# Scores of two attention head groups inside the first FFN's last steps, three score banks, and the last group's end inside the second FFN

### Which function is being tuned?

```python
x = x + mamba_layers(_layernorm(x))          # 2 layers, 512 tokens, width 128
x = x + ffn(_layernorm(x))                   # 8 experts, top 2
x = x + attention(_layernorm(x))             # 16 heads of 8, tril, ALiBi bias
x = x + ffn(_layernorm(x))                   # the same FFN again

def attention(x):                            # x is (8, 512, 128), one sequence a core
    k, q, v = split(x @ W_kqv + b_kqv)
    attn = einsum('bqhd,bkhd->bhqk', q, k) / sqrt(D)
    bias = where(j > i, NEG_INF, slopes[:, None, None] * tril(rel))
    attn = softmax(attn + bias)
    return einsum('bhqk,bkhd->bqhd', attn, v) @ W_proj + b_proj

def ffn(x):
    logits = x @ Ws + bs; topk_w, topk_idx = top_k(logits, 2); topk_w = softmax(topk_w)
    combine = sum(one_hot(topk_idx, E) * topk_w, axis=1)
    h = silu(x @ Wg[e]) * (x @ Wu[e]);  return sum_e (h @ Wd[e]) * combine[:, e]
```

### Which lines change?

The scores and maxima of the first two head groups (8 tasks, EARLY) are issued inside the last four steps of the first FFN's second chunk, two a step, in one bank of their own; for those steps (from BESIDE on) the gate products have one bank instead of two. Units -2 and -1 are gone, and unit 0 follows the FFN. From then on the scores rotate over three banks, not two. The first group's maxima, its shifted queries and the first chunk's values are made at step 9 of that FFN; the second chunk's projections move one to two units later, and VectorE takes over the last part of four of them from GpSimd. The product with the values has no bank of its own any more but shares the scratch bank s2. The last group's two products with the values, its transposition and normalisation are issued behind steps 0 and 1 of the second FFN. The diff leaves out the tables of ScalarE and GpSimd, which move in the same way, and a few names.

```diff
--- before.py
+++ after.py
 G4 = HEADS // GROUPS
 VG = CH * GROUPS
 NEG = -1e30
+BESIDE = CH * FP - 5
 SCORES = [(v, g, qbs) for v in range(VG) for qbs in (((0, 1),) if v < GROUPS else ((2,), (3,))) for g in (2, 3, 0, 1)]
 FIRST_SCORE = [sum(task[0] < v for task in SCORES) for v in range(VG + 1)]
 ROUNDS = [(v, r) for v in range(VG) for r in range(v // GROUPS + 1)]
 FIRST_ROUND = [sum(task[0] < v for task in ROUNDS) for v in range(VG + 1)]
+EARLY = FIRST_SCORE[2]
+MIXED_FROM = FP - EARLY // 2
 
 
 def offsets(**widths):
         ("m", 3): ((0, "pe_out", 2), (4, "pe_fx", 0), (5, "pe_logits", 0), (6, "pe_ct", 0),),
         ("f", 0): ((0, "pe_out", 3), (3, "pe_fx", 1), (4, "pe_logits", 1), (6, "pe_ct", 1),),
         ("f", 1): ((2, "pe_yt", 0), (4, "pe_ax", 0), (5, "pe_qk", 0, 0), (5, "pe_qk", 0, 1), (6, "pe_qk", 0, 2),
-                   (7, "pe_qk", 0, 3), (7, "pe_qk", 0, 4), (8, "pe_qk", 0, 5), (9, "pe_qk", 0, 6),
-                   (9, "pe_qk", 0, 7),),
-        ("a", -2): ((0, "pe_v", 0), (1, "pe_yt", 1),),
-        ("a", -1): ((-0.5, "pe_rt", 0), (1, "pe_ax", 1), (2, "pe_qk", 1, 0), (3, "pe_qk", 1, 1),),
-        ("a", 0): ((1, "pe_qk", 1, 2), (1, "pe_rt", 1), (3, "pe_qk", 1, 3),),
-        ("a", 1): ((0, "pe_pv", 0), (1, "pe_qk", 1, 4), (1, "pe_rt", 2), (2, "pe_tr", 0), (3, "pe_qk", 1, 5),),
-        ("a", 2): ((0, "pe_pv", 1), (1, "pe_qk", 1, 6), (1, "pe_rt", 3), (2, "pe_v", 1), (2, "pe_tr", 1),
+                   (6, "pe_qk", 0, 3), (7, "pe_qk", 0, 4), (7, "pe_qk", 0, 5), (8, "pe_qk", 0, 6),
+                   (8, "pe_qk", 0, 7), (9, "pe_rt", 0), (9, "pe_v", 0),),
+        ("a", 0): ((0, "pe_rt", 1), (1, "pe_yt", 1),),
+        ("a", 1): ((0, "pe_ax", 1), (0, "pe_pv", 0), (1, "pe_rt", 2), (1, "pe_qk", 1, 0), (1, "pe_qk", 1, 1),
+                   (2, "pe_tr", 0), (2, "pe_qk", 1, 2), (3, "pe_qk", 1, 3),),
+        ("a", 2): ((0, "pe_pv", 1), (1, "pe_rt", 3), (1, "pe_qk", 1, 4), (2, "pe_tr", 1), (3, "pe_qk", 1, 5),),
+        ("a", 3): ((0, "pe_pv", 2), (1, "pe_rt", 4), (1, "pe_qk", 1, 6), (2, "pe_tr", 2), (2, "pe_v", 1),
                    (3, "pe_qk", 1, 7),),
-        ("a", 3): ((0, "pe_pv", 2), (1, "pe_rt", 4), (2, "pe_tr", 2),),
-        ("a", 4): ((0, "pe_pv", 3), (1, "pe_rt", 5), (2, "pe_tr", 3), (3, "pe_pv", 4),),
-        ("a", 5): ((0, "pe_yq", 0), (1, "pe_pv", 5), (1, "pe_rt", 6), (2, "pe_ao", 0), (3, "pe_tr", 4),
-                   (3, "pe_pv", 6),),
-        ("a", 6): ((1, "pe_pv", 7), (1, "pe_rt", 7), (1, "pe_fx", 2), (2, "pe_logits", 2), (3, "pe_tr", 5),
-                   (3, "pe_pv", 8),),
-        ("a", 7): ((1, "pe_pv", 9), (1, "pe_ct", 2), (3, "pe_tr", 6), (3, "pe_pv", 10),),
-        ("f", 2): ((1, "pe_yq", 1), (2, "pe_ao", 1), (4, "pe_fx", 3), (5, "pe_logits", 3), (7, "pe_ct", 3),),
+        ("a", 4): ((0, "pe_pv", 3), (1, "pe_rt", 5), (2, "pe_tr", 3), (3, "pe_yq", 0),),
+        ("a", 5): ((0, "pe_ao", 0), (1, "pe_rt", 6), (1, "pe_pv", 4), (1, "pe_pv", 5), (2, "pe_tr", 4),
+                   (3, "pe_fx", 2),),
+        ("a", 6): ((0, "pe_logits", 2), (1, "pe_rt", 7), (1, "pe_pv", 6), (1, "pe_pv", 7), (2, "pe_tr", 5),
+                   (3, "pe_ct", 2),),
+        ("a", 7): ((1, "pe_pv", 8), (1, "pe_pv", 9), (2, "pe_tr", 6),),
+        ("f", 2): ((0, "pe_pv", 10), (0, "pe_pv", 11), (1, "pe_tr", 7), (2, "pe_yq", 1), (3, "pe_ao", 1),
+                   (5, "pe_fx", 3), (6, "pe_logits", 3), (8, "pe_ct", 3),),
         ("f", 3): ((3, "pe_yt", 2),),
...
                    (2, "dve_ffn_normed", 1), (3, "dve_fx", 1), (4, "dve_route_a", 1), (4.5, "dve_route_b", 1),
                    (8, "dve_cc", 1), (10, "dve_att_weights"),),
         ("f", 1): ((2, "dve_ffn_add", 0), (2, "dve_att_norm", 0), (3, "dve_att_normed", 0), (4, "dve_ax", 0),
-                   (5.5, "dve_qk", 0), (6.5, "dve_qk", 1), (6.5, "dve_qk", 2), (7.5, "dve_qk", 3),
-                   (8.5, "dve_qk", 4), (8.5, "dve_qk", 5), (9.5, "dve_qk", 6), (10, "dve_qk", 7),),
-        ("a", -2): ((0, "dve_v", 0), (1, "dve_ffn_add", 1), (1, "dve_att_norm", 1), (3, "dve_att_normed", 1),),
-        ("a", -1): ((0, "dve_qb", 0), (1, "dve_ax", 1),),
-        ("a", 0): ((2, "dve_qb", 1),),
-        ("a", 1): ((2, "dve_qb", 2), (3, "dve_yn", 0),),
-        ("a", 2): ((2, "dve_v", 1), (2, "dve_qb", 3), (3, "dve_yn", 1),),
-        ("a", 3): ((2, "dve_qb", 4), (3, "dve_yn", 2),),
-        ("a", 4): ((2, "dve_qb", 5), (3, "dve_yn", 3),),
-        ("a", 5): ((2, "dve_qb", 6), (2.0, "dve_att_add", 0), (3, "dve_yn", 4), (3, "dve_ffn_norm", 2),),
-        ("a", 6): ((0, "dve_ffn_normed", 2), (2, "dve_qb", 7), (2, "dve_fx", 2), (3, "dve_route_a", 2),
-                   (3, "dve_yn", 5),),
-        ("a", 7): ((0, "dve_route_b", 2), (2, "dve_cc", 2), (3, "dve_yn", 6),),
-        ("f", 2): ((2, "dve_att_add", 1), (2, "dve_ffn_norm", 3), (3, "dve_ffn_normed", 3), (4, "dve_fx", 3),
-                   (5, "dve_route_a", 3), (6, "dve_route_b", 3), (8, "dve_cc", 3),),
+                   (5.5, "dve_qk", 0, 0), (6.5, "dve_qk", 0, 1), (6.5, "dve_qk", 0, 2), (7.5, "dve_qk", 0, 3),
+                   (7.5, "dve_qk", 0, 4), (8.5, "dve_qk", 0, 5), (8.5, "dve_qk", 0, 6), (9, "dve_qb", 0),
+                   (9, "dve_v", 0), (9.5, "dve_qk", 0, 7),),
+        ("a", 0): ((0, "dve_qb", 1), (1, "dve_ffn_add", 1), (1, "dve_att_norm", 1), (3, "dve_att_normed", 1),),
+        ("a", 1): ((0, "dve_ax", 1), (1, "dve_qb", 2), (2, "dve_yn", 0), (2, "dve_qk", 1, 0), (2, "dve_qk", 1, 1),
+                   (3, "dve_qk", 1, 2),),
+        ("a", 2): ((0, "dve_qk", 1, 3), (1, "dve_qb", 3), (2, "dve_yn", 1),),
+        ("a", 3): ((1, "dve_qb", 4), (2, "dve_yn", 2), (2, "dve_v", 1),),
+        ("a", 4): ((1, "dve_qb", 5), (2, "dve_yn", 3),),
+        ("a", 5): ((0, "dve_att_add", 0), (0, "dve_ffn_norm", 2), (1, "dve_qb", 6), (2, "dve_ffn_normed", 2),
+                   (2, "dve_yn", 4), (3, "dve_fx", 2),),
+        ("a", 6): ((0, "dve_route_a", 2), (1, "dve_route_b", 2), (1, "dve_qb", 7), (2, "dve_yn", 5),
+                   (3, "dve_cc", 2),),
+        ("a", 7): ((2, "dve_yn", 6),),
+        ("f", 2): ((1, "dve_yn", 7), (3, "dve_att_add", 1), (3, "dve_ffn_norm", 3), (4, "dve_ffn_normed", 3),
+                   (5, "dve_fx", 3), (6, "dve_route_a", 3), (7, "dve_route_b", 3), (9, "dve_cc", 3),),
         ("f", 3): ((3, "dve_ffn_add", 2),),
...
 
 
         PB, PC, DECAY, Y = banks[0], banks[1], (banks[2], banks[3], banks[5]), banks[4]
-        G, U, O, CB = (banks[0], banks[2]), (banks[1], banks[3]), banks[4], banks[5]
-        SCORE, ST, YA = banks[0:2], banks[2:5], banks[5]
+        U, O, CB = (banks[1], banks[3]), banks[4], banks[5]
+        ST = banks[3], banks[1], banks[5]
+
+        def gate_bank(g):
+            return banks[2] if g % 2 and not BESIDE <= g < CH * FP else banks[0]
+
+        def score_bank(i):
+            return banks[2] if i < EARLY else banks[(2, 0, 4)[i % 3]]
 
 
         ld_x, ld_id, ld_a, ld_b, ld_att = [sem(f"x{c}_loaded") for c in range(CH)], sem("ident_loaded"), sem("first_loaded"), sem("rest_loaded"), sem("att_loaded")
...
             m.then_inc(down_done, 1)
 
-        def pe_gate_up(e, g):
+        def pe_gate(e, g):
             t, p = divmod(g, FP)
             if p == 0:
 
                     e.wait_ge(max_done, len(SCORES))
             if t == 0:
                 e.wait_ge(split_lo, p + 1)
-            wait(e, silu_done, g - 1)
+            wait(e, silu_done, g if BESIDE <= g < CH * FP else g - 1)
             for i in range(2):
-                m = three(e, G[g % 2][:, i * C:(i + 1) * C], pe_pair_weights("gate", p, i), t % 2)
+                m = three(e, gate_bank(g)[:, i * C:(i + 1) * C], pe_pair_weights("gate", p, i), t % 2)
             m.then_inc(gate_done, 1)
+
+        def pe_up(e, g):
+            t, p = divmod(g, FP)
             wait(e, s1_done, g)
             if t == CH and p == 0:
-                e.wait_ge(yc_done, VG)
                 e.wait_ge(aexp_done, G4 * len(ROUNDS))
             if p < E_:
                 m = e.matmul(CB[:, 0:C], sel8[:, p:p + 1].to_broadcast([P, P]), cc[:, t % 2, :], start=True, stop=True)
         def act_silu_gate(e, g):
             e.wait_ge(gate_done, g + 1)
             wait(e, prod_done, g - 1)
-            e.activation(sg[:, g % 2, :], G[g % 2][:], ACT.Silu).then_inc(silu_done, 1)
+            e.activation(sg[:, g % 2, :], gate_bank(g)[:], ACT.Silu).then_inc(silu_done, 1)
 
         def act_hi(e, g):
             e.wait_ge(prod_done, g + 1)
             e.matmul(b.bank[:, 0:C], qkl[:, n % 2, n // 2, :], axh[:], start=False, stop=False)
             b.filled(e.matmul(b.bank[:, 0:C], qkh[:, n % 2, n // 2, :], axl[:], start=False, stop=True))
 
+        DVE_PARTS = 2 * GROUPS + G4
+
+        def parts(n):
+
+            return (parts_done, n) if n <= DVE_PARTS else (parts_pool, n - DVE_PARTS)
+
         def act_qk(e, c, n):
             b, nn = scratch_of(("qk", c, n)), 2 * GROUPS * c + n
             b.ready(e, ("qk", c, n))
-            wait(e, parts_done, nn - 1)
```

(120 more changed lines are left out.)

### Where does the old version spend its time?

The page is one execution under the profiler, slowest core; times in us unless marked ns, Lnnn a source line. Parts: engine busy times, 40 slices in busy tenths (PEclk is TensorE's granted clock), DMA queues, the critical chain, the costliest instruction groups (busy, mean ns, idle before and its releaser), DMA issues. The chain is left out here.

```text
span 404.0 us, 5544 instructions; the slowest of 8 cores (390.8 to 404.0 us)
## 1 busy us (share of the span) xinstructions
PE 327.2 (81%) x1864; PEld 242.7 (60%) x1864; DVE 263.0 (65%) x546; ACT 204.6 (51%) x410; POOL 204.9 (51%) x204
## 2 busy tenths in 40 slices
PE   5965988697778865577698699589999879899995
PEld 4653644363445443337698698365655546789994
DVE  1417868987896999878956646744565521786662
ACT  2166696678578755523345445044234444544552
POOL 2019957987894599804635445356300000525563
PEclk9985989999999999689989989656555755989999
DMA  6400200010210020001200000000000000000000
GB/s 162 133 2 2 77 0 9 31 40 0 78 41 1 1 78 0 2 0 55 77 0 2 0 2 0 1 2 2 0 1 2 2 0 0 2 2 0 15 2 14
DMA packets 4448, 8.44 MB, mean 21 GB/s; under 512 B 442, under 2 KB 1978, under 8 KB 4420
## 3 DMA queue, kind: packets, MB, share of 16 engines
q1 hardware_dynamic: 4420, 8.09, 7.0%
HBM read 7.83 MB, written 0.26 MB: 20 GB/s over the span
## 5 line engine op out<-in xcount | busy, mean ns | idle before, releaser
L942 POOL TENSOR_TENSOR hidden_lo<-hidden,hidden_hi 128x512 fp32r<-128x512 f32 x44 | 56.7, 1289 | 96.9 <-ACT hidden_hi L921 96.9
L660 DVE TENSOR_TENSOR_SCAN drive_then_state<-bank,drive_then_state 128x512 f32<-128x512 f32 x64 | 75.4, 1209 | 5.8 <-POOL drive_then_state L652 5.2
L615 ACT ACTIVATE bank<-dt,a_neg 128x255 f32<-128x255 f32 x128 | 55.6, 468 | 37.8 <-DVE drive_then_state L660 37.5
L594 PE MATMUL bank<-state_c,ident 128*128 128x512 f32 x128 | 67.8, 651 | 1.9 <-DVE state_c L668 1.9
L571 PE MATMUL bank<-bc_split,row_select 128*128 128x256 f32 x128 | 42.0, 419 | 32.1 <-DVE state_c L668 27.8
L571 PEld LDWEIGHTS bank<-bc_split,row_select 128*128 128x128 f32 x128 | 23.1, 205 | 53.4 <-DVE state_c L668 32.3
L857 PE MATMUL bank<-ffn_xT_hi,ffn_w_hi 128*128 128x256 f32 x176 | 52.0, 295 | 0.0
L921 ACT ACTIVATE hidden_hi<-hidden 128x512 fp32r<-128x512 f32 x44 | 27.8, 632 | 47.5 <-PE bank L876 47.3
L859 PE MATMUL bank<-ffn_xT_lo,ffn_w_hi 128*128 128x256 f32 x176 | 50.3, 286 | 0.0
L858 PE MATMUL bank<-ffn_xT_hi,ffn_w_lo 128*128 128x256 f32 x176 | 50.2, 285 | 0.0
L668 DVE TENSOR_TENSOR state_c<-drive_then_state,bank 128x1024 f32<-128x1024 f32 x32 | 39.1, 1221 | 9.3 <-PE bank L571 7.2
(11 more groups left out here) (188 smaller groups left out, 645.3 us busy)
## 6 DMA issues: line engine op xcount, KB each, us to landing
ffn_w_raw<-in_wffn SPq DMA_DIRECT2D x11, 384.0 KB, 3.1
w_in<-in_win SPq DMA_DIRECT2D x2, 256.0 KB, 6.2
w_in_taps<-in_taps SPq DMA_DIRECT2D x1, 512.0 KB, 9.8
probs_T<-in_wqk SPq DMA_DIRECT2D x1, 512.0 KB, 4.3
row_params<-in_rows SPq DMA_DIRECT2D x1, 388.0 KB
probs_T<-in_fixed SPq DMA_DIRECT2D x1, 384.0 KB, 4.9
stream<-in_x SPq DMA_DIRECT2D x2, 128.0 KB, 3.6
w_out<-in_wout SPq DMA_DIRECT2D x1, 256.0 KB
```

The source lines that it names most:

```text
L594: m = e.matmul(Y[:], ident[:], hc[:, g % 2, i, :], start=(j == 0 and i == 0), stop=(j == PAIRS - 1 and i == 1))
L615: m = e.activation(DECAY[q % 3][:, hh * C + 1:(hh + 1) * C], dt[:, k % 2, hh, 1:], ACT.Exp, scale=aneg[:, n:n + 1])
L660: e.tensor_tensor_scan(row_, DECAY[q % 3][:], row_, 0.0, ALU.mult, ALU.add).then_inc(scan_done, 1)
L942: e.tensor_tensor(hl[:, g % 2, :], hf[:, g % 3, :], f32(hh_[:, g % 2, :]), ALU.subtract).then_inc(lo_done, 1)
```

### How long did it take before?

| | us |
|---|---|
| time, median of 3 runs | 405.39 (405.32 to 406.12) |
| the profiled execution's own time | 405.76 |
| its span, slowest of the 8 cores (core 5) | 404.0 |
| spans of all cores | 390.8 to 404.0 |
| PE (TensorE) busy | 327.2 (81%) |
| DVE (VectorE) busy | 263.0 (65%) |
| ACT (ScalarE) busy | 204.6 (51%) |
| POOL (GpSimd) busy | 204.9 (51%) |

### Did it help?

New time over old: 0.9627, so faster.

The changed kernel takes 389.95 us (389.42 to 391.09), the kernel before 405.36 in the same comparison: a ratio of 0.9627, 95% interval 0.9585 to 0.9668. It is 15.4 us faster, well beyond the forecast of 398.4 and outside its range of 393.0 to 402.5. The first four experiments ran on one chip, the last two on another, and each of their ratios is to executions of the kernel before that were timed together with the run.

A forecast was written before the change was run, and what follows sets the result against it. Attention bound by TensorE at a low clock (0.51), its entry by the chain of scores, maxima and transposes; -12.1 + 3.4 + 4.5 - 2.3 = -6.5 us, with another -0.5 for the clock 398.4 us, range 393.0 to 402.5.

The forecast's parts named there:

- The entry's 12.1 us: Entry of attention, from first score to first transposed score: the change removes it, -12.1 us.
- Scores inside the FFN for 4.5 us: Last FFN steps: about 3 us of added TensorE work plus 1.5 us of waits, +4.5 us in all.
- The danger named for this stretch: Last four FFN steps: TensorE waits, its clock falls to 0.50, time about 407 us; chance of slower 0.08.
- The end moved into the second FFN for -2.3 us: End of attention: 4.1 us leave the low clock and cost about 2 us in the second FFN, net -2.3 us.
- The middle of attention at +2.9 us: Attention: three transposes and two projections stay, 3.4 us given back; a clock held up longer takes off 0.5 us.
- The row that was read: Attention after its entry: TensorE busy 20.70 of 21.00 us at a granted 0.51, so taken as bound by TensorE.
- The third bank: Scores of attention over three banks: claimed to bring nearly nothing, since TensorE hardly waited.
- the strongest term: Removal of the entry of attention, -12.1 us, the largest term of the sum.

The follow-up runs named there:

- The first four experiments: Changed kernel with two score banks, 393.64 us; end put back, 397.73; entry brought back, 402.54; kernel before with 31 useless matmuls in its entry, 405.09.
- the last two: Changed kernel with the entry brought back and 31 useless matmuls in its pauses, 402.11 us; with the entry brought back and two score banks, 400.05 us.

### Why the kernel became faster by more than was predicted

The main cause of the 15.4 us is the removal of the two units of scores alone between the first FFN and unit 0 (the entry of attention), in which TensorE worked only 13.54 of 19.70 us and the granted clock fell. With these units brought back and everything else as changed, the kernel took 402.54 us, 0.996 of the kernel before, instead of 389.95, which is 0.963; the slowest span rose by 9.5 us, leaving out two cores that were granted about 0.8 already in the first FFN. The side tasks in their new places add to it, and the third score bank does so with the new entry. Below, the middle of attention is the stretch from the first to the last exponential. Point by point, against -16.1 us of span on the slowest core:

- **The entry's 12.1 us: right.** The prediction removed the time from the first score to the first transposed score, 12.1 us. From the FFN's last SiLU to the first exponential it was 19.7 us and is 7.9, 11.8 less. The chain of scores, maxima, transposes and the second chunk's norm held it, and nothing of that chain is left there.
- **Scores inside the FFN for 4.5 us: somewhat too small.** The stretch from the 19th to the 22nd SiLU grew from 9.1 to 15.5 us, 6.4. Of these, 4.8 us are more busy time of TensorE (13.87 against 9.10), where the prediction had about 3, and 1.6 us are waits, where it had 1.5. With the scores taken out again the stretch was 11.0 us, 4.5 less; of the 1.9 us that remain over the kernel before, 1.6 are two waits for ScalarE's copies of the first chunk's projections, some of which are issued one step earlier. The danger named for this stretch, a fall of the clock, did not come: it was 1.00 on seven of the eight cores, and 3.4 us at the low level on the last, which took 16.8 us.
- **The end moved into the second FFN for -2.3 us: the size was about right.** On the slowest cores it was -3.6 + 1.0 = -2.6 us. With only the end put back, core against core, it was 2.7 - 1.2 = 1.5 us where the clock was low in that end, and 0.1 to 0.2 us where it was full.
- **The middle of attention at +2.9 us: this step failed.** The prediction took the units as full and their clock as given, added 3.4 us for work that stays and took off 0.5 for the clock. (Three transposes of 0.66 us and its 1.5 us for two projections make 3.5; in the old entry these projections took 1.8 us, from 264.66 to 266.48.) The middle went from 69.1 to 62.0 us, a miss of 10 us. With -7.1 in place of +2.9 the sum of -7.0 becomes -17.0, near the measured -16.1. Three things were overlooked.
  - *The units were not full.* The row that was read, 20.70 of 21.00 us busy, was one full part of it. Over the whole middle TensorE idled 69.1 - 62.7 = 6.4 us, for scratch banks, ScalarE's copies and the router. With the old entry, two score banks and only the side tasks in their new places, a core at a clock of 0.69 took 59.6 us where the kernel before took 63.6 at 0.69, with the same busy time: 4.0 us.
  - *The third bank was not worth nothing.* The prediction put it at nearly nothing because TensorE hardly waited. Taking it from the changed kernel lengthened the middle from 59.8 to 63.4 us at a clock of 0.70, and the time to 393.64. Little of it was waiting, 0.5 us; why the same matmuls were busy 3.1 us longer stays open. With the old entry it showed nothing: the time with two banks was 400.05 and the middle as long in the mean.
  - *The clock is not a constant of the stage.* Before the change the same middle took 59.9 us on a core at 0.76 and 69.1 on three cores at 0.57, and the slowest core counts. The low clock had come in the entry, at 251 to 256 us and 10 to 14 us ahead of the first exponential on all eight cores, and on six of them it lasted into unit 0. With the entry gone, apart from 3.4 us on one core inside the FFN, it came only 0.6 to 3.9 us behind the first exponential, and the worst middle was granted 0.67. That the entry's pauses lower the clock of the middle is supported, not proved. For it: with three banks the middle was granted 0.63 in the mean with the old entry and 0.70 with the new one; and in one profile of a kernel with the old entry and matmuls of no use in its pauses, the six cores that began the middle at 1.00 took at most 57.4 us, the two that began it at the low level 64.4 and 64.3. Against it: those matmuls left the time at 1.000 of the kernel before, the same matmuls in the kernel before left two cores at 66.8 us although their clock had held through the entry, and with two score banks and the old entry the shortest middle, 57.0 us, was on a core that began it at the low level.
- **The prediction was 398.4 us, in a range of 393.0 to 402.5.** The direction and the strongest term were right, the total too small by 8.4 us.

The Trainium skill, TensorE: Matmul & The Clock Gate, Part 1, calls the throttled state the default, which activity releases. The pauses of the old entry agree (granted 0.65 to 0.74 there, and 1.00 all through on nine of the fourteen cores compared once they were filled), but on two cores the measurement differs: TensorE was busy for 21.03 of 22.80 us and then for 62.41 of 64.40 on one of them, and was granted 0.63 and 0.57.

How the parts of the middle add up on the slowest core is only partly separated: 4.0 us for the new places and 3.6 for the third bank were measured at equal clocks, but each of them also moved the clock, so they can't be added to the clock's share. Nor do the parts add up as times: with the old entry the rest of the change showed at most 0.7% (ratios of 0.996 with three banks and 0.993 with two), and the whole change 3.7%. Why the clock stays low over a middle that is nearly full was not settled.

### What carries over to other kernels?

Before forecasting the stage of a many-core kernel, read it on every core: a stretch with the same instructions that takes 59.9 us at a clock of 0.76 on one core and 69.1 at 0.57 on another has the clock as its variable, and pauses ahead of it may be part of what sets that clock. Removing a thin stretch of TensorE was worth here its own 12.2 us less the 4.5 us of its work that went elsewhere, and 2.1 us more behind it on the slowest core. A row of one full window says nothing on the waits of the rest; take the idle time of the whole stage and name its releasers. When the slowest of eight cores counts, an edit that helps some of them can show nothing in the time, and one profile of one execution can flatter it.

### What did the runs show of the hardware?

- The same instructions between the same two events took 57.4 us on one core and 64.4 on another of the same execution, with granted clocks of 0.67 and 0.57. Within this execution the difference was there at the start of the stretch: the second core had been at the low level since 254 us, the end of the FFN. In another kernel (old entry, two score banks) a core that began the stretch at the low level had the shortest one, 57.0 us, so the start does not decide it alone.
- 31 matmuls of no use, 4.4 us of TensorE at the full clock, shortened the entry from 19.7 us to 17.9 on the cores where the clock held. Where it had fallen ahead of them, two cores were back at the full clock within 7 us and took 20.1 us; two others took 22.8 and 22.7 us, and 21.03 us of work in the 22.80 did not bring it back.
- A longer middle did not go with a lower clock: with two score banks instead of three the middle of attention was longer (62.4 against 59.5 us in the mean) and its granted clock in the mean higher, 0.72 against 0.70; with the old entry it was 0.66 against 0.63.
